# Turning h0 of the first batch on TensorE instead of by transposing transfers, in a two-layer graph network with a new order of its head

## The diff under test

TensorE transposes h0 of batch 0 (float32, against the identity) into a part of PSUM; ScalarE copies the result to float16 as the high part and VectorE subtracts for the low part, both straight into the turned buffer. ScalarE's and GpSimd's split of h0 and 16 transposing transfers of batch 0 go away. The transfers of adj's high part no longer wait for the low part, and the low parts are turned by a table of their own, the second four of them behind the high ones; y waits for them only where the flag is set, and VectorE waits for them before yT_lo is written over their source. The tables of slots of the first four batches are replaced by others (some are shown).

```diff
+        h0_on_pe = sem("h0_on_pe")
+        h0_first_hi = sem("h0_first_hi")
+        h0_first_lo = sem("h0_first_lo")
...
# SyncE
                 for n in tiles_at(TURN_ADJ, time):
+                    sp.wait_ge(adj_hi_ready, n + 1)
+                    sp.dma_start_transpose(adjT_hi[:, :, n * P:(n + 1) * P], adj_rows_hi[:, n % 4, :])\
+                        .then_inc(adj_hi_turned[n % 4], 16)
+                for n in tiles_at(TURN_ADJ_LO, time):
                     sp.wait_ge(adj_lo_ready, n + 1)
-                    for rows, turned in ((adj_rows_hi, adjT_hi), (adj_rows_lo, adjT_lo)):
-                        sp.dma_start_transpose(turned[:, :, n * P:(n + 1) * P], rows[:, n % 4, :])\
-                            .then_inc(adj_turned[n % 4], 16)
+                    sp.dma_start_transpose(adjT_lo[:, :, n * P:(n + 1) * P], adj_rows_lo[:, n % 4, :])\
+                        .then_inc(adj_lo_turned[n % 4], 16)
...
# GpSimd (ScalarE's H0_HI likewise)
-                for n in tiles_at(H0_LO.of(b), time):
+                for n in tiles_at([] if b.first else H0_LO.of(b), time):
...
# ScalarE
+                for n in tiles_at(H0T_HI, time):
+                    act.wait_ge(h0_on_pe, n + 1)
+                    act.activation(h0T_of(first, 0, n), s2_rows[1][:, 0:C].rearrange("p (k c) -> p k c", k=K), ACT.Copy)\
+                        .then_inc(h0_first_hi, 1)
...
                     if n >= 4:
-                        act.wait_ge(adj_turned[n % 4], 32)
+                        act.wait_ge(adj_hi_turned[n % 4], 16)
                     act.activation(adj_rows_hi[:, n % 4, :], adj_stage[n % 4], ACT.Abs, accum_out=adj_sums[:, n:n + 1])\
...
# VectorE
+                for n in tiles_at(H0T_LO, time):
+                    dve.wait_ge(h0_first_hi, n + 1)
+                    dve.tensor_tensor(h0T_of(first, 1, n), s2_rows[1][:, 0:C].rearrange("p (k c) -> p k c", k=K),
+                                      h0T_of(first, 0, n), ALU.subtract).then_inc(h0_first_lo, 1)
...
                     if n >= 4:
                         dve.wait_ge(low_summed, n + 1 - 4)
+                        dve.wait_ge(adj_lo_turned[n % 4], 16)
...
# TensorE
-                for turned in adj_turned:
-                    pe.wait_ge(turned, 64)
+                for turned in adj_hi_turned:
+                    pe.wait_ge(turned, 32)
                 pe.wait_ge(inexact_ready, 1)
...
-                        pe.wait_ge(h0_turned[n], b.count(32, 32))
+                        if b.first:
+                            pe.wait_ge(h0_first_lo, n + 1)
+                        else:
+                            pe.wait_ge(h0_turned[n], 32)
...
+                for n in tiles_at(TURN_H0_FIRST, time):
+                    pe.wait_ge(h0_ready, n + 1)
+
+                    at_least(pe, h0_first_lo, n)
+                    for k in range(K):
+                        last = pe.transpose(s2_rows[1][:, k * P:(k + 1) * P], h0_of(first, n)[:, k * P:(k + 1) * P], ident[:, :])
+                    last.then_inc(h0_on_pe, 1)
...
# tables of slots, batch 0 and what is done once
-TURN_ADJ = [950, 979, 1008, 1042, 1205, 1234, 1268, 1293]
+TURN_ADJ = [812, 824, 867, 1072, 1349, 1361, 1374, 1386]
+TURN_ADJ_LO = [880, 1137, 1180, 1193, 1399, 1416, 1436, 1453]
...
+H0T_HI = [168, 217, 286, 336, 389, 495, 568, 633]
+H0T_LO = [183, 245, 307, 366, 414, 513, 583, 681]
+TURN_H0_FIRST = [153, 201, 271, 315, 374, 448, 521, 617]
-TURN_H0 = [[153, 184, 241, 283, 327, 398, 443, 473],
-           [811, 837, 889, 1067, 1093, 1123, 1149, 1179]]
+TURN_H0 = [[],
+           [949, 1107, 1154, 1205, 1231, 1257, 1287, 1323]]
...
```

More of the change, by code:

```diff
@@ L56 @@
 LOAD_X = Times([2, 21, 122, 136, 138, 197, 247, 288],
[4 rows of a table removed]
[4 rows of a table added]
 STATS0 = Times([27, 38, 45, 57, 118, 209, 311, 334],
[4 rows of a table removed]
[4 rows of a table added]
 RSTD0 = Times([140, 419],
[L67 to L70, removed]
+              [125, 238],
+              [440, 1019],
+              [1355, 1707],
+              [2364, 2811])
 SHIFT0 = Times([81, 383],
[L72 to L75, removed]
+               [141, 267],
+               [519, 1040],
+               [1365, 1723],
+               [2379, 2821])
@@ L76 @@
 RELU0 = Times([66, 91, 262, 334, 411, 485, 528, 582],
[4 rows of a table removed]
[4 rows of a table added]
 H0_HI = Times([126, 276, 370, 410, 508, 559, 564, 675],
[4 rows of a table removed]
+              [],
[3 rows of a table added]
 H0_LO = Times([310, 312, 368, 448, 465, 491, 562, 792],
[4 rows of a table removed]
+              [],
[3 rows of a table added]
 DOTS = Times([96, 124, 244, 372, 452, 462, 480, 486],
[4 rows of a table removed]
[4 rows of a table added]
 SPREAD = Times([224, 308, 471, 533, 544, 554, 609, 610],
[4 rows of a table removed]
[4 rows of a table added]
 LOAD_ADJ = Times([360, 587, 588, 624, 714, 1081, 1143, 1327],
[4 rows of a table removed]
[4 rows of a table added]
                  at_end=([], [1, 2]))
 SCORES = Times([640, 693, 756, 829, 855, 947, 1149, 1363],
[4 rows of a table removed]
[4 rows of a table added]
                at_end=([], [1, 11]))
@@ L145 @@
 ROWS_LO = Times([617, 674, 815, 884, 1141, 1233, 1491, 1520],
[4 rows of a table removed]
[4 rows of a table added]
                 at_end=([], [0, 8, 21, 27]))
 TURN = Times([601, 674, 745, 862, 1298, 1319, 1491, 1527],
[4 rows of a table removed]
[4 rows of a table added]
              at_end=([], [0, 3, 27, 61]))
 RECIP = Times([1543],
-              [792],
-              [1919],
-              [2857],
+              [903],
+              [1978],
+              [2932],
               at_end=([], [22]))
 ATT = Times([1048, 1100, 1152, 1204, 1756, 1807, 1859, 1911],
[4 rows of a table removed]
[4 rows of a table added]
             at_end=([], [0, 1, 193, 245, 297, 349]))
@@ L197 @@
                  [],
-                 [1755, 1872, 1955, 2002, 2019, 2032, 2141, 2145],
-                 [2889, 2893, 2953, 2983, 3277, 3307, 3387, 3391],
+                 [1961, 2072, 2080, 2089, 2097, 2110, 2174, 2313],
+                 [2937, 2959, 3011, 3029, 3334, 3361, 3395, 3429],
                  at_end=([], [53, 91, 113, 126, 958, 1036, 1062, 1088]))
 ADD_X = Times([1676, 1685, 1687, 1716, 2005, 2013, 2051, 2074],
[3 rows of a table removed]
[3 rows of a table added]
               at_end=([], [137, 170, 273, 291, 478, 493, 519, 545]))
@@ L208 @@
 STATS1 = Times([1633, 1801, 1864, 1934, 2099, 2130, 2228, 2230],
[3 rows of a table removed]
[3 rows of a table added]
                at_end=([], [151, 271, 296, 304, 517, 543, 551, 559]))
 RSTD1 = Times([1718, 2176],
-              [1077, 1237],
-              [2188, 2366],
-              [3121, 3472],
+              [1125, 1364],
+              [2294, 2432],
+              [3313, 3527],
               at_end=([], [314, 568]))
 SHIFT1 = Times([1972, 2231],
-               [1094, 1278],
-               [2219, 2385],
-               [3150, 3482],
+               [1204, 1400],
+               [2315, 2442],
+               [3334, 3541],
@@ L222 @@
                at_end=([], [324, 578]))
 RELU1 = Times([1973, 2002, 2013, 2123, 2199, 2223, 2260, 2266],
-              [1122, 1229, 1262, 1275, 1319, 1337, 1361, 1393],
-              [2222, 2242, 2297, 2326, 2387, 2394, 2428, 2442],
-              [3153, 3271, 3308, 3386, 3485, 3499],
+              [1245, 1320, 1342, 1360, 1411, 1436, 1450, 1474],
+              [2318, 2332, 2366, 2415, 2461, 2485, 2499, 2514],
+              [3337, 3360, 3483, 3500, 3549, 3573],
               at_end=([3, 5], [326, 357, 384, 414, 581, 588, 614, 641]))
@@ L228 @@
 H1_HI = Times([2003, 2032, 2086, 2154, 2213, 2248, 2262, 2285],
-              [1236, 1247, 1282, 1293, 1332, 1346, 1370, 1401],
-              [2231, 2251, 2306, 2346, 2407, 2423, 2437, 2451],
-              [3223, 3315, 3320, 3403, 3494],
+              [1309, 1337, 1355, 1406, 1424, 1445, 1459, 1483],
+              [2327, 2373, 2410, 2446, 2470, 2494, 2508, 2522],
+              [3377, 3431, 3507, 3512, 3558],
               at_end=([2, 4, 7], [364, 391, 409, 423, 595, 621, 647, 653]))
 H1_LO = Times([1826, 1942, 2029, 2200, 2262, 2315, 2361, 2453],
-              [1246, 1258, 1295, 1307, 1348, 1368, 1393, 1418],
@@ L235 @@
-              [2268, 2313, 2325, 2353, 2414, 2430, 2444, 2458],
-              [3230, 3334, 3400, 3457],
+              [1322, 1344, 1373, 1415, 1431, 1458, 1473, 1490],
+              [2352, 2380, 2420, 2459, 2477, 2501, 2515, 2529],
+              [3392, 3461, 3536, 3561],
               at_end=([0, 1, 3, 4], [371, 398, 416, 441, 602, 628, 654, 666]))
 ADD_BIAS = Times([2037, 2522, 2590, 2604, 2680, 2682, 2764, 2885],
-                 [1269, 1318, 1335, 1539, 1600, 1655, 1668, 1703],
-                 [2375, 2616, 2773, 2878, 2907, 2994, 3255, 3280],
-                 [3308],
+                 [1514, 1555, 1593, 1683, 1716, 1742, 1768, 1811],
+                 [2557, 2618, 2644, 2656, 2724, 3002, 3027, 3156],
+                 [3509],
```

(118 more changed lines are left out.)

## The computation

```python
# layer 0: graph attention
h0 = relu(layernorm(x))
h = h0 @ W
s1, s2 = h @ a[:F], h @ a[F:]
e = leaky_relu(s1[:, :, None] + s2[:, None, :], 0.2) * adj
x = x + elu(softmax(e, axis=2) @ h + beta * h)
# layer 1: graph convolution
h1 = relu(layernorm(x))
x = x + (adj @ h1) @ weight + bias
```

## The kernel as it stood

| quantity | value |
|---|---|
| median of 3 runs | 1858.32 us (1858.22 to 1860.63) |
| profiled execution | 1858.93 us, span 1857.1 us |
| PE busy, whole span | 1798.0 us (97%) |
| DVE / ACT / POOL busy, whole span | 78% / 56% / 43% |
| PE busy, 0 to 100 us | 65.45 us |
| PE busy, 100 to 180 us | 61.44 us, granted clock 0.87 to 0.92 of full |
| PE busy, 180 to 600 us | all of it, granted clock 1.00 |
| DVE busy, 50 to 100 us | 48.79 of 50 us |
| DMA engines, share, 50 to 80 us | 1.01 to 1.12 |

### Profiler output for the unedited kernel

The page is one execution under the profiler, slowest core; times in us unless marked ns, Lnnn a source line. Parts: engine busy times, 40 slices in busy tenths (PEclk is TensorE's granted clock), DMA queues, the critical chain, the costliest instruction groups (busy, mean ns, idle before and its releaser), DMA issues.

```text
span 1857.1 us, 26217 instructions
## 1 busy us (share of the span) xinstructions
PE 1798.0 (97%) x8331; PEld 820.8 (44%) x8331; DVE 1448.2 (78%) x2461; ACT 1048.7 (56%) x1600; POOL 793.0 (43%) x648
## 2 busy tenths in 40 slices
PE   4887999999999999999999999999999999999999
PEld 1333444444444444444444444444444444444444
DVE  7988978887877878887887878877887787877342
ACT  5876664655646556564655646456564555646231
POOL 2255254543536434263443535435253543536141
PEclk9998999999999999999999999999999999999999
DMA  6987944646355462654646364462653546354301
GB/s 207 219 174 169 236 113 114 159 103 166 107 142 136 122 182 64 160 148 107 160 110 157 110 145 131 122 182 59 163 149 108 160 101 166 108 146 120 76 23 46
DMA packets 379635, 249.33 MB, mean 134 GB/s; under 512 B 313040, under 2 KB 313040, under 8 KB 379472
## 3 DMA queue, kind: packets, MB, share of 16 engines
q1 hardware_dynamic: 379472, 247.27, 52.0%
HBM read 138.15 MB, written 33.55 MB: 92 GB/s over the span
## 4 chain that ended last, share of the span: by engine, by line
PE 89%; SPq 2%; DVE 2%; issue 1%; ACT 1%; POOL 1%; DMA 0%; POOLq 0%; DVEq 0%; ACTq 0%
PE sums L1054 65%; PE sums L1060 12%; PE sums L1066 12%; SPq L598 1%; SPq L630 1%; PE s_rows L1024 1%; DVE elu L935 0%; DVE stats_of L1006 0%; DVE rows_lo L953 0%; POOL h_lo L691 0%; DVE elu L937 0%; DVE stats_of L985 0%; POOL x L684 0%; DMA adjT_lo<-yT_lo 0%; DVE shift L878 0%
## 5 line engine op out<-in xcount | busy, mean ns | idle before, releaser
L1054 PE MATMUL sums<-PT,h_hi 128*128 128x512 f16 x1792 | 533.0, 379 | 0.0
L1054 PE MATMUL sums<-PT,h_lo 128*128 128x512 f16 x896 | 339.6, 379 | 0.0
L703 POOL TENSOR_TENSOR h_lo<-h,h_hi 128x512 f16<-128x512 f32 x128 | 166.5, 1302 | 398.6 <-ACT h_hi L812 398.6
L684 POOL TENSOR_TENSOR x<-x,elu 128x512 f32<-128x512 f32 x124 | 166.1, 1345 | 362.0 <-DVE elu L937 189.6
L1054 PEld LDWEIGHTS sums<-PT,h_hi 128*128 128x128 f16 x1792 | 175.2, 98 | 211.6 <-issue 1.1
L1060 PE MATMUL sums<-adjT_hi,h_hi 128*128 128x512 f16 x1024 | 244.1, 380 | 11.3 <-issue 10.3
L1066 PE MATMUL sums<-adjT_hi,h_lo 128*128 128x512 f16 x1024 | 243.9, 380 | 0.0
L691 POOL TENSOR_TENSOR h_lo<-h,h_hi 128x512 f16<-128x512 f32 x128 | 168.7, 1320 | 115.9 <-ACT h_hi L797 115.9
L1054 PE MATMUL sums<-w_hi,yT_hi 128*128 128x512 f16 x512 | 194.0, 379 | 0.0
L1054 PE MATMUL sums<-w_lo,yT_hi 128*128 128x512 f16 x512 | 194.0, 379 | 0.0
L1054 PE MATMUL sums<-w_hi,yT_lo 128*128 128x512 f16 x512 | 194.0, 379 | 0.0
(11 more groups left out here) (131 smaller groups left out, 2909.6 us busy)
## 6 DMA issues: line engine op xcount, KB each, us to landing
adj_in<-in_adj_dram SPq DMA_DIRECT2D x128, 512.0 KB, 4.0
x<-in_x_dram SPq DMA_DIRECT2D x124, 256.0 KB, 3.2
out_dram<-x SPq DMA_DIRECT2D x124, 256.0 KB, 2.5
x_in<-in_x_dram SPq DMA_DIRECT2D x120, 256.0 KB, 3.5
h_hi<-in_adj_dram SPq DMA_DIRECT2D x4, 512.0 KB, 4.8
PT<-rows_hi SPq DMA_TRANSPOSE x128, 3.5
PT<-rows_lo SPq DMA_TRANSPOSE x128, 3.3
h_lo<-in_adj_dram SPq DMA_DIRECT2D x4, 512.0 KB, 5.2
```

Source lines behind the costliest of these rows:

```text
L684: pool.tensor_tensor(x1_of(b, n), x1_of(b, n), elu[:, n % 2, :], ALU.add).then_inc(x1_ready, 1)
L703: pool.tensor_tensor(h0_lo[:, b.parity, n, :], h0_of(b, n), h0_hi[:, b.parity, n, :], ALU.subtract)\
L1054: last = pe.matmul(bank, stationary, moving, start=(j == 0), stop=(j == len(pairs) - 1))
```

## On the chip

New time over old: 1.0055, so slower.

| quantity | before | after |
|---|---|---|
| median, same chip | 1858.15 us (1857.87 to 1860.63, 6 runs) | 1868.99 us (1866.04 to 1870.45, 6 runs) |
| ratio to before | | 1.0055 (1.0044 to 1.0066) |
| profiled execution | 1858.93 us, span 1857.1 us | 1869.8 us, span 1868.0 us |
| first product of batch 0 with h | 62.59 us | 75.93 us |
| first product of y of batch 0 | 151.37 us | 155.60 us |

The changed kernel is slower by 10.8 us. The two spans split that in two: y of batch 0 starts 4.2 us later, and what follows takes 6.7 us longer.

What follows compares the result with a forecast made beforehand. The start without a gap of y of batch 0 was taken to bound the kernel: at most 8.3 us gained, less 5.4 us of subtractions, leaves 2.9 us, put at 3 us: 1855 us, range 1848 to 1862.

Steps and rivals of the forecast that it cites:

- the removed transfers: In the head: 16 transposes of h0 removed, helping the queue and first products, which are not what ends last; no gain priced.
- the early products of y: First part of y of batch 0, four products ending at 159.91 us; with adjT_hi in time, done before h1_lo.
- the rest of y: Batch 0: could start at 151.61 us when h1_lo ends, or 157.0 us if all added VectorE work reaches h1_lo.
- no loss behind y: TensorE has no idle time from 300 us on, so the change can only act on the head.
- the gain from adj's low part: Before y of batch 0: adj's low transfers out of y's way, worth at most 8.3 us.
- the price of the subtractions: VectorE in the head: eight more subtractions from PSUM at 0.68 us, 5.4 us on a full engine.
- The sentence for the other side: Shared PSUM area: VectorE loses another 1 us per tile, h1_lo 13.4 us late, time 1863 us; slower had chance 0.25.

## Afterwards

### Why the prediction was wrong

The forecast was 3 us faster (1855 us, 1848 to 1862); the change made the kernel 10.8 us slower (1868.99 against 1858.15 us).

**The main cause** is the new order of the head, the replaced tables of slots. With the change's own code and the old order (three of VectorE's new subtractions placed so that they hardly wait) the kernel took 1861.1 us; with the new tables 1869.0 us, 7.9 us more. The second cause is the work that h0 on TensorE gives to VectorE, which was full in the head. By runs, one step after the other:

| step | time | difference |
|---|---|---|
| the kernel before | 1858.4 us | |
| adj's low part turned apart, old order | 1855.5 us | -2.9 us |
| and h0 of batch 0 on TensorE, old order with hardly any VectorE waits | 1861.1 us | +5.6 us |
| and the new tables: the change as it was made | 1869.0 us | +7.9 us |

The steps add up to 10.6 of the 10.8 us; by its interval each time is good to about 2 us. The parts aren't independent, and another way through them shares the loss out differently: adj's low part apart and the new tables, with h0 left on the transposing transfers, took 1868.5 us, 13.0 us more than in the old order (1855.5 us), and h0 on TensorE then added 0.5 us. By either way the tables are the largest part.

**The step that failed: the new order had no term in the sum.** The forecast took the removed transfers and the added subtractions and kept the rest of the head as it was: the early products of y (its first part) would be done before the last h1_lo, and the rest of y would start when that came, at 157.0 us. The last h1_lo did come near that, at 158.44 us, but the early products were not done: y began at 155.60 us, later than before (151.37 us), and its rest at 164.85 us, 7.9 us later than forecast. Two things kept y: the flag, which VectorE wrote at 151.1 us, 8.5 us later than before, and a spread of batch 2 that the new tables put ahead of y in TensorE's queue and that waited 2.53 us for VectorE after the flag was written. No run moved the spread alone.

The forecast also had no loss behind y: it reasoned that TensorE has no idle time from 300 us on, and priced y's start alone. From y's start to the end the changed kernel took 1712.4 us, 6.7 us more than before. TensorE's waits there came to 7.6 us against 2.8 us; the longest, 2.3 us, goes back to a reload in SyncE's queue that waited for a store to land, with the turning of attention rows behind it. Of the other 1.9 us some 0.9 us are a lower granted clock at y's start, and for the last 1.0 us no place was found. Against the same code in the old order (spans 1868.0 and 1859.4 us) the new tables cost 3.4 us ahead of y's start (155.60 against 152.23 us) and 5.2 us behind it (1712.4 against 1707.2 us).

**Right in kind, too large: the gain from adj's low part.** It was said that with adjT_hi in time the early products of y would be done before h1_lo is, worth up to 8.3 us. With this part alone, in the old order, y started 5.4 us earlier (145.93 us), and 2.9 us of that reached the end. The high part was still late: its last two transfers held the queue for 6.32 us, and y began 7 us after the four tiles of h1_lo that its first part needs were ready.

**About right in the old order: the price of the subtractions.** 8 x 0.68 = 5.4 us was forecast to reach the end in full. With no waits around them, h0 on TensorE cost 5.6 us by runs. That it is the subtractions alone is not shown: with zeros from ScalarE in their place the kernel took 1858.2 us, 2.9 us below the same kernel without the waits and still 2.7 us above the one with adj's low part alone. In the new order the same part cost 0.5 us; there the low parts of h0 @ W stand late in VectorE's queue with or without it.

**The sentence for the other side** said that VectorE would wait for ScalarE's copies at the shared PSUM area, about 1 us per tile, and gave 1863 us. It happened in the old order, where three of eight subtractions stood too early in VectorE's queue and waited 4.7 us in all; moving these three by one or two instructions took the time from 1865.8 to 1861.1 us. In the change as made VectorE waited before none of them, so the kernel was slow for another reason than this sentence gave. Its tables do other work first, which puts the low parts of h0 @ W late, and with them the first product with h, at 75.93 instead of 62.59 us.

**Why the removed transfers gave nothing that shows.** The forecast said that they help the queue and the first products, which aren't what ends last. The trace of the kernel before bears this out: sixteen transposing transfers were saved, but the four waits of TensorE for them in batch 0 before (4.7 us in all) were followed by a wait for VectorE at the end of the same products (4.09 us before the first product with h), and VectorE had almost no idle time there (0.3 us of waits from 10 to 75 us). A transpose itself was cheap on TensorE: 273 ns (median) for 128 x 128 float32. The Trainium skill, "VectorE: DVE Perf Modes", section "Rules for kernel authors", advises TensorE for a 128 x 128 transpose if PSUM is fine as the place of the result. The trace agrees that the transpose is cheap there; but the result had to leave PSUM in two parts, and VectorE's part, 0.68 us a tile, fell on the engine that was full. The Trainium skill, "Perfetto Trace Analysis", section "Optimizing Scalar/DVE Operations", says that with a saturated VectorE it may make sense to move work to ScalarE or GpSimd; the runs point the same way: this change did the opposite, took the split from ScalarE and GpSimd, and in the old order paid 5.6 us.

### What to carry to other kernels

Where one engine has no idle time in a stretch, price a change there by that engine's added busy time first; work taken off a queue that isn't last, sixteen transfers here, gave nothing back that showed. When a change comes with a new order of the queues, the order is a term of its own (7.9 us here): run the new code in the old order before judging either. And before giving up on a chain through three engines, look for the idle time just before its instructions: three subtractions that stood one or two places too early in VectorE's queue cost 4.7 us here.

### What was not expected of the hardware

Nothing in the engines' own times: the subtraction from PSUM took 684 ns against 680 ns for the like of it before. What surprised was the queue. In the kernel with adj's low part apart in the old order two transposing transfers of adj's high part, one behind the other, held SyncE's queue for 6.32 us, the second of them 4.90 us of that; in the changed kernel four held it for 5.42 us, about 1.3 us each. The DMA engines' busy share was 1.14 in the first stretch and 0.76 in the second; whether that is what set the hold was not tested.
